# x3 of all nodes beside the rows gather, a node stage with lagged statistics, and gamma and beta inside VectorE's two norm instructions a row

**Trace summary.** The page is one execution under the profiler, slowest core; times in us unless marked ns, Lnnn a source line. Parts: engine busy times, 40 slices in busy tenths (PEclk is TensorE's granted clock), DMA queues, the critical chain, the costliest instruction groups (busy, mean ns, idle before and its releaser), DMA issues. The chain is left out here.

```text
span 7283.8 us, 86711 instructions
## 1 busy us (share of the span) xinstructions
PE 3966.4 (54%) x14186; PEld 2453.9 (34%) x14186; DVE 4530.0 (62%) x15559; ACT 1991.0 (27%) x5060; POOL 3606.7 (50%) x3944
## 2 busy tenths in 40 slices
PE   2888886777877785078874120040044643333555
PEld 1555453333533353055543120030033532222444
DVE  5777776997379986278834831850875134444566
ACT  1777774111111111045521110020012210000577
POOL 0777776776643302722265145227256756666222
PEclk9888997998589955578855675575555555555555
DMA  4333332111410033222211032023034112222455
GB/s 186 122 123 123 123 123 79 26 26 52 136 60 25 23 123 107 52 66 69 68 50 31 27 76 43 3 86 54 2 132 138 53 34 32 32 32 32 130 153 147
DMA packets 319466, 546.06 MB, mean 75 GB/s; under 512 B 71167, under 2 KB 102575, under 8 KB 319370
## 3 DMA queue, kind: packets, MB, share of 16 engines
q1 hardware_dynamic: 215882, 404.56, 16.7%
q0 software_dynamic: 103488, 140.52, 10.0%
HBM read 262.27 MB, written 285.30 MB: 75 GB/s over the span
## 5 line engine op out<-in xcount | busy, mean ns | idle before, releaser
L1636 DVE SCALAR_TENSOR_TENSOR work<-psL,w_ring,work 128x128 f32<-128x128 f32 x2352 | 702.3, 342 | 0.0
L1547 POOL DMA_INDIRECT sums_all<-gat_dram,src_slot_i x392 | 370.8, 946 | 588.4 <-PEq L1531 469.5
L1606 ACT ACTIVATE work<-psT 128x128 f32<-128x128 f32 x784 | 214.9, 277 | 1335.3 <-PE psT L1565 1335.3
L1578 PE MATMUL psL<-Wrel,work 128*128 128x512 f32 x784 | 431.6, 632 | 209.3 <-DVE work L1636 192.5
L947 DVE SCALAR_TENSOR_TENSOR work<-carry,in_first,sums_all 128x128 f32<-128x128 f32 x1176 | 430.8, 428 | 73.6 <-PE psT L702 53.6
L810 ACT ACTIVATE work<-psT 128x512 f32<-128x512 f32 x343 | 203.9, 595 | 902.2 <-PE psT L702 901.9
L1917 POOL DMA_INDIRECT U_dram<-work,add_row x196 | 311.3, 1588 | 230.7 <-DMA U_dram<-work,add_row 187.1
L1565 PE MATMUL psT<-ident,work 128*128 128x128 f32 x784 | 289.8, 375 | 221.0 <-DMA work<-x_dram,src_i 110.5
L1579 PE MATMUL psL<-Wrel,work 128*128 128x512 f32 x784 | 401.8, 594 | 0.0
L1840 DVE SCALAR_TENSOR_TENSOR sums_all<-sums_all,same_ring (+1 forms) x1176 | 378.6, 382 | 21.4 <-DVE same_ring L1830 10.0
L1935 PE MATMUL psT<-work,ones 128*128 128x128 f32 x392 | 155.7, 501 | 408.7 <-DVE work L1974 408.7
(11 more groups left out here) (354 smaller groups left out, 11786.5 us busy)
## 6 DMA issues: line engine op xcount, KB each, us to landing
x_dram<-sums_all SPq DMA_DIRECT2D x294, 256.0 KB, 2.1
work<-x_dram SPq DMA_DIRECT2D x245, 256.0 KB, 2.8
gat_dram<-RW SPq DMA_DIRECT2D x147, 264.0 KB, 2.0
U_dram<-sums_all SPq DMA_DIRECT2D x1, 25872.0 KB
sums_all<-U_dram SPq DMA_DIRECT2D x98, 264.0 KB
sums_all<-in_x SPq DMA_DIRECT2D x98, 256.0 KB, 3.0
z_dram<-sums_all SPq DMA_DIRECT2D x98, 256.0 KB, 3.0
x_dram<-work SPq DMA_DIRECT2D x98, 256.0 KB, 2.6
```

Source lines behind the costliest of these rows:

```text
L1547: nc.gpsimd.indirect_dma_start(to, None, table, row_index).then_inc(s(f"row{j}"), 16)
L1578: A.matmul(out[:, 0:512], g.T2[j % 2], g.Wrel[layer][:, 0:512], start=True, stop=True)
L1636: ins = V.scalar_tensor_tensor(out, p, w, out, ALU.mult, ALU.add)
```

**Starting point.**

| what | before |
|---|---|
| time, median of 3 runs | 7278.56 us (7266.9 to 7295.38) |
| the profiled execution's own time | 7285.64 us |
| its span | 7283.8 us |
| busy: PE / DVE / ACT / POOL | 3966.4 / 4530.0 / 1991.0 / 3606.7 us |
| statistics of the node stage (L1427), first to last start | 149.3 to 1224.1 us |
| indirect DMAs of both `rows` gathers, first to last start | 4267.1 to 5104.0 us |
| bytes moved by DMA | 546.06 MB |

**Task.**

```python
x = layernorm(x + L0(x, edges))       # relational conv: relu(x @ root1 + b1 + ...), again with root2   -> x1
x = layernorm(x + L1(x, edges))       # gated layer, below                                              -> x2
x = layernorm(x + L2(x, edges))       # 3 attention layers; a node with no edge gets the bias b[2]      -> x3
x = layernorm(x + L3(x, edges))       # attention with residual projection, elu                         -> out

def layernorm(x): m = mean(x, -1); v = var(x, -1); return (x - m) / sqrt(v + 1e-5)

def L1(h):                            # m = h @ W_self.T + b_self + mean of neighbours @ W_neigh.T + ...
    gate = sigmoid(concat([h, m], -1) @ W_gate.T + b_gate)
    v = gate * m + (1 - gate) * h
    out = (v - mean(v)) * rsqrt(var(v) + 1e-5) * ln_gamma + ln_beta
    return relu(out)
```

**Modification.** The fourth norm (x3, tag TD) leaves the node stage. A new function `all_x3` reads all rows of x2 back from DRAM, 1024 nodes a turn in 49 turns, adds the bias, normalizes and stores x3, on SyncE's queue, VectorE and ScalarE, beside the first of the two `rows` gathers, which becomes a function of its own. In both kernels VectorE applies the norms of a turn with the statistics of the turn before; it did so first in its turn, and now does so after it has taken this turn's statistics. Gamma and beta are operands of VectorE's two norm instructions a row, `(v - mean) * gamma` and `v * rstd + beta`, and GpSimd's passes are gone. The shift `-mean * rstd` is one VectorE instruction instead of two of GpSimd. The pipeline is 12 turns ahead and 2 behind instead of 8 and 1, the loop is unrolled by 8 instead of 4, and several buffers are 4 or 8 deep instead of 2 or 4. TensorE and ScalarE do the same work per chunk in another order, except for ScalarE's x3.

```diff
-    U = 4
+    U = 8
...
 def node_turns(eng, n, ahead, behind, turn):
     U = Turns.U
-    start = 2 * U
+    start = U
     count = (n - 1 - ahead - start) // U
...
     n = NCH
-    AHEAD_N, BEHIND_N = 8, 1
+    AHEAD_N, BEHIND_N = 12, 2
...
-            def shifts(t):
-                w = stats_turn(t, -1)
-                if w is None:
-                    return
-                means = g.st4[w.slot(2)][:, 8:16, 1]
-                after_turn(pool, "stats", w)
-                for name, c in (("x2", t.at(-2)), ("x3", t.at(-3))):
-                    if c is not None:
-                        after(pool, name, c)
-                pool.sem_inc(s("turn_pool"), 1)
-                POOL.tensor_scalar(g.nb4[w.slot(2)], means, -1.0, None, ALU.mult).then_inc(s("negated"), 1)
-                after_turn(pool, "negated", w)
-                after_turn(pool, "rs", w)
-                POOL.tensor_tensor(g.nb4[w.slot(2)], g.nb4[w.slot(2)], g.rs4[w.slot(2)][:, 8:16], ALU.mult).then_inc(s("nb"), 1)
             def turn(t):
-                shifts(t)
                 scatter(t, 0)
-                c = t.at(0)
-                if c is not None:
-                    after(pool, "x2", c)
-                    freed(pool, "x3", c, 2)
-                    stored(pool, "x3", c, 2)
-                    POOL.tensor_tensor(X3[c.slot(2)], X2[c.slot(2)], spread(g.gat_bias[2]), ALU.add).then_inc(s("x3p"), 1)
-                c = t.at(1)
-                if c is not None:
-                    v = VV[c.slot(4)]
-                    after(pool, "vn", c)
-                    POOL.tensor_tensor(v, v, spread(g.gamma), ALU.mult).then_inc(s("vg"), 1)
-                    after(pool, "vg", c)
-                    POOL.tensor_tensor(v, v, spread(g.beta), ALU.add).then_inc(s("vb"), 1)
                 scatter(t, 1)
             run(pool, turn)
...
                 w = stats_turn(t, -1)
                 if w is not None:
                     after_turn(act, "stats", w)
-                    for name, c in (("x1", t.at(1)), ("vn", t.at(-1))):
-                        if c is not None:
-                            after(act, name, c)
+                    reached(act, "x1", t.at(4))
+                    reached(act, "vn", t.at(-1))
+                    if stats_turn(t, -2) is not None:
+                        after_turn(act, "rs", stats_turn(t, -2))
                     ACTE.activation(g.ln4[:], g.st4[w.slot(2)][:, :, 2], ACT.Ln, bias=g.eps[:, 0:1], scale=1.0 / D).then_inc(s("ln"), 1)
                     after_turn(act, "ln", w)
                     if stats_turn(t, -3) is not None:
                         after_turn(act, "nb", stats_turn(t, -3))
                     ACTE.activation(g.rs4[w.slot(2)], g.ln4[:], ACT.Exp, scale=-0.5).then_inc(s("rs"), 1)
...
                 c = t.at(-1)
                 if c is not None:
                     after_turn(act, "nb", w)
+                    stored(act, "x2", c, 4)
                     for j in range(G4):
-                        ins = ACTE.activation(X3[c.slot(2)][:, j, :], X3[c.slot(2)][:, j, :], ACT.Identity,
-                                              bias=shift(w, TD, j), scale=rstd(w, TD, j))
-                    ins.then_inc(s("x3"), 1)
...
+                        ins = ACTE.activation(X2[c.slot(4)][:, j, :], VV[c.slot(8)][:, j, :], ACT.Identity,
+                                              bias=g.nb4[w.slot(2)][:, j:j + 1], scale=rstd(w, TC, j))
+                    ins.then_inc(s("x2"), 1)
...
-            def normed(t, tag, src, dst, name):
-                w = stats_turn(t, -1)
-                after_turn(dve, "rs", w)
-                for j in range(G4):
-                    ins = V.tensor_scalar(dst[:, j, :], src[:, j, :], mean(w, tag, j), rstd(w, tag, j), ALU.subtract, ALU.mult)
-                ins.then_inc(s(name), 1)
...
             def turn(t):
-                c = t.at(3)
-                if c is not None:
-                    stored(dve, "x1", c, 4)
-                    freed(dve, "w", c, 4)
-                    freed(dve, "x1Tp", c, 4)
-                    normed(t, TA, M[c.slot(2)], Y[c.slot(4)], "x1")
-                c = t.at(1)
-                if c is not None:
-                    normed(t, TB, VV[c.slot(4)], VV[c.slot(4)], "vn")
-                c = t.at(4)
+                c = t.at(7)
                 if c is not None:
                     after(dve, "z2p", c)
-                    V.scalar_tensor_tensor(M[c.slot(2)], bank(t, Z2), 0.0, X[c.slot(4)], ALU.max, ALU.add).then_inc(s("y"), 1)
+                    z2 = g.bank4[(5 * (t.e - 1) + Z2) % 4]
+                    V.scalar_tensor_tensor(M[c.slot(4)], z2, 0.0, X[c.slot(8)], ALU.max, ALU.add).then_inc(s("y"), 1)
                 c = t.at(2)
                 if c is not None:
                     after(dve, "g", c)
-                    V.tensor_tensor(G[c.slot(2)], G[c.slot(2)], gate_view(c)[:, :, 0:D], ALU.mult).then_inc(s("v"), 1)
+                    V.tensor_tensor(G[c.slot(4)], G[c.slot(4)], gate_view(c)[:, :, 0:D], ALU.mult).then_inc(s("v"), 1)
+                c = t.at(0)
+                if c is not None:
+                    v = VV[c.slot(8)]
+                    after(dve, "vn", c)
+                    V.scalar_tensor_tensor(v, v, 0.0, Y[c.slot(8)], ALU.max, ALU.add).then_inc(s("w"), 1)
+                c = t.at(2)
+                if c is not None:
+                    after(dve, "v", c)
+                    freed(dve, "x2", c, 8)
+                    V.tensor_tensor(VV[c.slot(8)], G[c.slot(4)], Y[c.slot(8)], ALU.add).then_inc(s("v2"), 1)
                 if stats_turn(t, -2) is not None and stats_turn(t, 0) is not None:
                     after_turn(dve, "nb", stats_turn(t, -2))
                 taken = None
-                c = t.at(4)
+                c = t.at(7)
                 if c is not None:
                     after(dve, "y", c)
-                    taken = stats(t, TA, M[c.slot(2)])
-                c = t.at(2)
-                if c is not None:
-                    after(dve, "v", c)
-                    freed(dve, "x2", c, 4)
-                    V.tensor_tensor(VV[c.slot(4)], G[c.slot(2)], Y[c.slot(4)], ALU.add).then_inc(s("v2"), 1)
+                    taken = stats(t, TA, M[c.slot(4)])
                 c = t.at(0)
                 if c is not None:
-                    after(dve, "x3p", c)
-                    taken = stats(t, TD, X3[c.slot(2)])
+                    after(dve, "w", c)
+                    taken = stats(t, TC, VV[c.slot(8)])
                 c = t.at(2)
                 if c is not None:
                     after(dve, "v2", c)
-                    taken = stats(t, TB, VV[c.slot(4)])
+                    taken = stats(t, TB, VV[c.slot(8)])
+                if taken is not None:
+                    taken.then_inc(s("stats"), 1)
+                w = stats_turn(t, -1)
+                if w is not None:
+                    after_turn(dve, "rs", w)
+                    reached(dve, "x2", t.at(-3))
+                    V.scalar_tensor_tensor(g.nb4[w.slot(2)], g.st4[w.slot(2)][:, 8:12, 1], -1.0, g.rs4[w.slot(2)][:, 8:12],
+                                           ALU.mult, ALU.mult).then_inc(s("nb"), 1)
                 c = t.at(1)
                 if c is not None:
-                    v = VV[c.slot(4)]
-                    after(dve, "vb", c)
-                    V.scalar_tensor_tensor(v, v, 0.0, Y[c.slot(4)], ALU.max, ALU.add).then_inc(s("w"), 1)
-                    after(dve, "w", c)
-                    taken = stats(t, TC, v)
-                if taken is not None:
-                    taken.then_inc(s("stats"), 1)
+                    v = VV[c.slot(8)]
+                    for j in range(G4):
+                        ins = V.scalar_tensor_tensor(v[:, j, :], v[:, j, :], mean(w, TB, j), g.gamma[:], ALU.subtract, ALU.mult)
+                    ins.then_inc(s("vg"), 1)
+                c = t.at(6)
+                if c is not None:
+                    stored(dve, "x1", c, 8)
+                    freed(dve, "w", c, 8)
+                    freed(dve, "x1Tp", c, 8)
+                    for j in range(G4):
+                        ins = V.tensor_scalar(Y[c.slot(8)][:, j, :], M[c.slot(4)][:, j, :], mean(w, TA, j), rstd(w, TA, j),
+                                              ALU.subtract, ALU.mult)
+                    ins.then_inc(s("x1"), 1)
+                c = t.at(1)
+                if c is not None:
+                    v = VV[c.slot(8)]
+                    after(dve, "vg", c)
+                    for j in range(G4):
+                        ins = V.scalar_tensor_tensor(v[:, j, :], v[:, j, :], rstd(w, TB, j), g.beta[:], ALU.mult, ALU.add)
+                    ins.then_inc(s("vn"), 1)
             run(dve, turn)
...
+def all_x3(g, s, block):
+    nc = g.nc
+    V, ACTE = nc.vector, nc.scalar
+    J = 8
+    n = -(-N // (J * P))
+    run = lambda eng, turn: node_turns(eng, n, 3, 1, turn)
+    X, X3, ST, LN, RS, NB = g.dX, g.dX3, g.dst, g.dln, g.drs, g.dnb
...
+    def _(sp):
```

(151 more changed lines are left out.)

116 lines of the change are left out of this document (54 added, 62 removed).

**After the run.** Change in run time: -2.7%.

The changed kernel takes 7085.67 us, the median of 4 runs (7077.69 to 7095.03), where the kernel before took 7282.68 us beside it. The ratio is 0.9731 (95% interval 0.9707 to 0.9755): 2.7% or 197 us faster.

The account below looks back on a forecast made before the run. VectorE sets the node stage's pace, with TensorE the next bound after the change: 7279 - 108 (node turns) + 10 (longer pipeline) + 15 (gather stretching) = 7196 us; predicted 7195 us, between 7100 and 7275.

Parts of the forecast that it names:

- The wait for rstd goes: Node stage: most of VectorE's 2.3 us a turn of idle time ahead of the first norm was to go.
- VectorE's own work stays about 8.3 us a turn: Node stage: VectorE's removed and added instructions nearly balance, from 8.4 us busy a turn to about 8.3.
- The eight instructions with gamma and beta: Node stage, VectorE: added 128x128 instructions at 0.32 us each, 2.6 us a turn in all.
- the slowed addition: Node stage, VectorE: addition taking 1776 ns beside GpSimd's passes, a like-sized one 672; losing most of the excess saves 1.1 us.
- TensorE holds the turn at 9.6 us: Node stage: TensorE, busy 9.1 us a turn, is the next bound; 98 turns x 1.1 saves 108 us.
- The longer pipeline gives back 10 us: Node stage: the longer pipeline was to cost about 10 us of the saving.
- x3 beside the gather costs 15 us: Row gather: shares 0.62 for x3 and 0.36 for the gather nearly fill the DMA engines; 15 us allowed for stretching.
- the forecast's bad case: Node turn stays 10.7 us, gather stretches 55 us, with longer fill 7345 us; slower by over 0.5% had chance 0.10.

**Why the prediction was wrong.**

The forecast was a gain of 84 us, to 7195 us; the gain was 197 us. The errors partly cancelled: the stage over all nodes gained 182 us more than forecast, x3 beside the gather cost 87 us more, and some 19 us fell in stages that the change does not touch. Point by point:

- **The wait for rstd goes: right in size, not in cause.** Before the change VectorE waited 2.3 us a turn of 10.7 us ahead of its norms. After it the waits of VectorE are 0.2 us a turn (3.1 + 2.9 us in 38 turns). The forecast took this wait for the time between statistics and rstd. It was mostly a ring of three engines: VectorE's norm for x1, TensorE's transposes and gate product, ScalarE's gate and, behind it, rstd, and VectorE's next norm, 11.2 us in the turn followed in the trace. There 2.15 us of a wait of 2.83 were spent behind the gate. The new order puts a turn between norm and transposes, between transposes and product, and between product and gate.
- **VectorE's own work stays about 8.3 us a turn: nearly right.** It is 291.4/38 = 7.7 us. The eight instructions with gamma and beta cost 86.0/38 = 2.3 us instead of 2.6; the slowed addition went from 1776 to 684 ns, as forecast.
- **TensorE holds the turn at 9.6 us, as it was busy 9.1 us a turn: this step failed.** The turn is 7.9 us with TensorE busy all the time. The 9.1 us were the mean of two kinds of turns. In about half of the turns of before the granted clock was 1.00, TensorE was busy 8.3 us and the turn took 9.9 to 10.0 us; in the others the clock fell to 0.50 for a part of the turn, TensorE was busy 9.4 to 10.9 us and the turn took 10.9 to 12.4. Without a pause the clock is 0.99, and the same transposes take 275 instead of about 350 ns. With VectorE's norms back at the head of its turn, TensorE's same instructions were busy 243/19 = 12.8 us a turn at a clock of 0.61. A busy time that includes a throttled clock is no floor. The node stage gained 280 us where 98 were forecast, and this is the main part of the error.
- **The longer pipeline gives back 10 us: no run shows this term.** The first statistics start at 149.3 us before and 149.5 after, and the stage's end follows the last ones by 12.0 and 8.7 us.
- **x3 beside the gather costs 15 us: mis-sized.** It cost 102 us, more than even the 55 us of the forecast's bad case. The forecast added the shares, 0.62 and 0.36, and found the DMA engines nearly full. But the gather's packets took 63.5% of the DMA engines' time when the two shared them, and x3 got 120 GB/s of the 209 it needed. With x3's loads left out, the stretch became 84 us shorter.

The main cause of the measured outcome is that the lagged order opens the ring, so that TensorE works without a pause at the full clock: 10.7 to 7.9 us a turn, 280 us over 98 turns. Against the turns of before that ran at the full clock it is some 2.1 us a turn (9.95 to 7.84 us, 206 us in 98 turns); I estimate the falls of the clock at the rest, some 0.7 us a turn (about 70 us).

Four runs bear on this. The changed kernel with VectorE's norms moved back to the head of its turn closed a ring again and took 7842 us, and with ScalarE's rstd at the head of its turn too 7811 us, both 7.3% more than before the change. Gamma and beta on VectorE alone, in the old order, made the kernel 6.0% slower (7731 us), so taking these two passes from GpSimd brings nothing without the lag. With x3 back in the lagged node stage that stage was still 217 us shorter than before, so x3's leaving is not the main cause.

The 280 us are not the lag's alone. Behind the lagged order it matters that GpSimd's passes are gone, because they can slow VectorE's instructions: with three passes a turn put back beside the changed node stage, and nobody waiting for them, the stage took 153 us longer. That holds for the place where they were put; the one pass of the kernel with x3 back in the node stage left VectorE's additions at 679 and 706 ns. x3's move was a net loss: with x3 back in the lagged node stage the kernel had 0.9679 of the time before, instead of 0.9731. The lag alone, with GpSimd's passes still in the chain of waits, was not run, and the deeper buffers, the unrolling by 8 and the shift on VectorE were not taken apart from it.

**What to carry to other kernels.**

Before a turn's busy times are added up, follow one turn in the timeline from an engine's wait back to the same wait one turn earlier: if the way leads through several engines, the turn can be that ring, and a lag between its steps opens it. An engine's busy time with a low granted clock in it is no floor for the turn without the pauses; split it by turns of either clock first. Work that is moved beside a transfer needs the DMA engines' time, and the share of the transfer that is there grows when another joins it, so here the shares measured alone did not add (36.6% alone, 63.5% in company).

**What the runs showed of the hardware.**

VectorE's instructions with two inputs in SBUF wait for GpSimd's passes: 684 ns became 1721 for an addition of 128x512, and the four instructions of 128x128 with beta went from 1.14 to 2.71 us, while 128x512 with one input in PSUM stayed at 673 ns. It goes the other way too: with x3 in the node stage, GpSimd's copy of 128x2 took 1283 ns, where it took 203 in the kernel with the three passes, and its pass of 128x512 took 1851 ns instead of 1292 before the change, while VectorE's instructions with beta kept their 339 ns. The Trainium skill, "SBUF — State Buffer", section "Who interferes with whom", says that a VectorE instruction with two SBUF inputs contends with a GpSimd instruction that reads SBUF, and that the order of issue decides who blocks. The trace agrees on the contention, and in part on the order. With the three passes, an addition that began 0.4 us after a pass (701.91 and 701.50 us) ended 0.55 us after it; with x3 in the node stage, the pass that began 0.52 us after the first beta instruction (702.49 and 701.97 us) was the one that took longer. But with gamma and beta on VectorE in the old order the beta instructions began 0.4 us before the pass (713.09 and 713.50 us), and it was they that took longer, so the recorded starts do not always tell who waits.

TensorE's clock and the waits lengthen each other, as far as the traces show; no run tried the clock by itself. In the kernel before, TensorE paused for 1.5 to 1.7 us in a turn, and where the clock then fell to 0.50 the turn took 10.9 to 12.4 us instead of 9.9 to 10.0. With gamma and beta on VectorE in the old order it was at 0.50 through a whole turn of some 15 us, where a pair of gate products took 1.22 instead of 0.70 us. The Trainium skill, "TensorE: Matmul & The Clock Gate", section "Part 1: The HAM clock gate (the "warmup" mystery)", says that the throttled state is the default and activity releases it. The trace agrees in the stage without pauses, at 0.99. It does not where TensorE was busy without a pause from 703 to 711 us of the kernel with gamma and beta on VectorE, by the profile, and the clock stayed at 0.50.

The gather's packets grew dearer in company: 16 x 200 us x 0.366 / 5114 = 0.23 us each alone, and 16 x 260 us x 0.635 / 6224 = 0.42 us beside x3's transfers, while a load of 512 KB landed in 27.9 us at the median instead of 3.6 after the gather's end.
